# Operands and tokens of a non-local stage moved through scratch memory, in fewer and larger transfers

### What does this kernel compute?

```python
def _L1_conv_ref(x, Wg, bg, Wz, bz):
    b, c, h, w = x.shape                 # 32, 32, 32, 32
    n = h * w
    xf = x.reshape(b, c, n)
    g_x = jnp.einsum('bcn,oc->bno', xf, Wg) + bg
    theta = xf.transpose(0, 2, 1)
    f = jnp.einsum('bnc,bcm->bnm', theta, xf)
    f_div_C = jax.nn.softmax(f, axis=-1)
    y = jnp.einsum('bnm,bmo->bno', f_div_C, g_x)
    y = y.transpose(0, 2, 1).reshape(b, CI, h, w)
    W_y = jnp.einsum('oi,bihw->bohw', Wz, y) + bz[None, :, None, None]
    return W_y + x
```

### What does the change do?

The operands of images 0 and 2 are issued directly, the right operand by SyncE and the left by GpSimd, the high rows after the high split and the low rows after the low one. For images 1 and 3 the split is written to scratch memory in DRAM (three slots of high, one of low, so that both orders are three slots in a row) and read back, one transfer per operand. The tokens go through scratch as well, one write per half and one load per part instead of four. A store takes one or two transfers instead of four. `shift_row(0)` and `shift_row(1)` move ahead in SyncE's order, and the weights of the values move behind the next attention unit on GpSimd.

```diff
@@ -271,6 +271,7 @@
         n_ops = [sem(f"n_ops{i}") for i in range(QUAD)]
         n_c = [sem(f"n_c{u}") for u in range(HALVES * IMGS)]
         n_left = sem("n_left")
+        n_kept, n_tokens = [[sem(f"{n}{h}") for h in range(HALVES)] for n in ("n_kept", "n_tokens")]
         n_xq = [sem(f"n_xq{u}") for u in range(HALVES * IMGS)]
         n_out = [sem(f"n_out{n}") for n in range(2)]
 
@@ -1271,9 +1272,10 @@
             def max_scores(m):
                 i, s = divmod(m, 2 * BLOCKS)
                 if s == 0:
-                    pe.wait_ge(n_ops[i], OPERANDS if i != 2 else OPERANDS // 2)
-                    if i == 2:
-                        pe.wait_ge(n_left, OPERANDS // 2)
+                    pe.wait_ge(n_zero, 2 * IMGS)
+                    pe.wait_ge(n_ops[i], 16 * 2 if i % 2 else DIRECT // 2)
+                    if i % 2 == 0:
+                        pe.wait_ge(n_left, DIRECT // 2 * (i // 2 + 1))
                 if m < 2:
                     pe.wait_ge(a_red, 4 * TOTAL)
                 if m == THIRD_BANK_AT:
@@ -1374,7 +1376,7 @@
 
         def stored(u):
 
-            return 16 * QUAD * (u // 2)
+            return 16 * (1, 2)[u % 2] * (u // 2)
 
         def nl_vector(dve):
             def maxima(m):
@@ -1409,7 +1411,7 @@
                 dve.wait_ge(n_res, u)
                 nc.vector.tensor_tensor(tmp[:, u % 2, :], pnum, rcp[:, u % 2, :], ALU.mult).then_inc(n_tmp, 1)
                 dve.wait_ge(n_tmp, u + 1)
-                dve.wait_ge(n_xq[u], 16 * QUAD)
+                dve.wait_ge(n_xq[u], 16)
                 dve.wait_ge(n_out[u % 2], stored(u))
                 add_tokens(nc.vector, u).then_inc(n_res, 1)
 
@@ -1479,29 +1481,56 @@
                 after(pool, n_res, u - 1)
                 nc.gpsimd.tensor_tensor(tmp[:, u % 2, :], nd2[:, u % 2, 0:P], rcp[:, u % 2, :], ALU.mult).then_inc(n_tmp, 1)
                 pool.wait_ge(n_tmp, u + 1)
-                pool.wait_ge(n_xq[u], 16 * QUAD)
+                pool.wait_ge(n_xq[u], 16)
                 after(pool, n_out[u % 2], stored(u))
                 add_tokens(nc.gpsimd, u).then_inc(n_res, 1)
 
             for u in range(PARTS - 1):
                 finish(u)
 
-        OPERANDS = 12 * 16
+        DIRECT = 12 * 16
+        SLOTS = 4
         ROWS = P // SIDE
-
-        def operand_rows(queue, i, tiles, loaded):
+        split_rows = nc.dram_tensor("split_rows", [HALVES, SLOTS, 2, C, TOK], F32, kind="Internal").ap()
+        token_rows = nc.dram_tensor("token_rows", [HALVES, 2, C, TOK], F32, kind="Internal").ap()
+        LEFT = (lop, ((0, hi4), (2, hi4)), ((1, lo4),))
+        RIGHT_SIDE = (rop, ((0, hi4), (1, hi4)), ((2, lo4),))
+
+        def direct_rows(queue, i, side, loaded):
 
             h, j = divmod(i, 2)
-            for dst, parts in tiles:
-                for n, part in enumerate(parts):
+            dst, high, low = side
+            for arrived, parts in ((n_hi, high), (n_lo, low)):
+                queue.wait_ge(arrived, h + 1)
+                for n, part in parts:
                     for s in range(2):
                         r = slice(64 * s + C * j, 64 * s + C * j + C)
                         queue.dma_start(dst[C * n:C * n + C, i, s * HALF:(s + 1) * HALF].bitcast(F32),
                                         half_cols(part, h)[r].bitcast(F32)).then_inc(loaded, 16)
 
-        LEFT, RIGHT_SIDE = ((lop, (hi4, lo4, hi4)),), ((rop, (hi4, hi4, lo4)),)
-
         def nl_sync(sp):
+            def by_image(rows):
+
+                return rows.rearrange("j c (s t) -> s (j c) t", s=2)
+
+            def keep_high(h):
+                sp.wait_ge(n_hi, h + 1)
+                for slot in (0, 1, 3):
+                    sp.dma_start(by_image(split_rows[h, slot]), half_cols(hi4, h).bitcast(F32)).then_inc(n_kept[h], 16)
+
+            def keep_low(h):
+                sp.wait_ge(n_lo, h + 1)
+                sp.dma_start(by_image(split_rows[h, 2]), half_cols(lo4, h).bitcast(F32)).then_inc(n_kept[h], 16)
+
+            def keep_tokens(h):
+                sp.dma_start(by_image(token_rows[h]), half_cols(xb, h)).then_inc(n_tokens[h], 16)
+
+            def operands(i):
+                h, j = divmod(i, 2)
+                sp.wait_ge(n_kept[h], 16 * SLOTS)
+                for dst, first in ((lop, 1), (rop, 0)):
+                    sp.dma_start(dst[0:3 * C, i].bitcast(F32), split_rows[h, first:first + 3, j]).then_inc(n_ops[i], 16)
+
             def shift_row(u):
                 sp.wait_ge(n_cr, u + 1)
                 h = u % 2
@@ -1511,28 +1540,35 @@
             def beside(u):
 
                 (h, j), s = divmod(u // 2, 2), u % 2
-                r = slice(64 * s + C * j, 64 * s + C * j + C)
-                for q in range(QUAD):
-                    sp.dma_start(xq[C * q:C * q + C, u, :], half_cols(xb, h)[r, q * P:(q + 1) * P]).then_inc(n_xq[u], 16)
+                sp.wait_ge(n_tokens[h], 16)
+                sp.dma_start(xq[:, u, :], token_rows[h, j, :, s * HALF:(s + 1) * HALF].rearrange("c (q t) -> q c t", q=QUAD))\
+                    .then_inc(n_xq[u], 16)
 
             def store(u):
                 sp.wait_ge(n_res, u + 1)
-                for q in range(QUAD):
-                    y = (u % 2 * HALF // SIDE + ROWS * q + SHIFT) % SIDE
-                    sp.dma_start(out[u // 2, :, y:y + ROWS, :], res[C * q:C * q + C, u % 2]).then_inc(n_out[u % 2], 16)
-
-            sp.wait_ge(n_lo, 1)
-            sp.wait_ge(n_zero, 2 * IMGS)
-            for i in range(2):
-                operand_rows(sp, i, LEFT + RIGHT_SIDE, n_ops[i])
+                first, image = u % 2 * HALF // SIDE + SHIFT, out[u // 2]
+                whole = min(SIDE - first, HALF // SIDE) // ROWS
+                sp.dma_start(image[:, first:first + ROWS * whole, :].rearrange("c (q y) x -> q c (y x)", q=whole),
+                             res[0:C * whole, u % 2].rearrange("p y x -> p (y x)")).then_inc(n_out[u % 2], 16)
+                if whole < QUAD:
+                    sp.dma_start(image[:, 0:ROWS, :], res[C * whole:P, u % 2]).then_inc(n_out[u % 2], 16)
+
+            direct_rows(sp, 0, RIGHT_SIDE, n_ops[0])
+            keep_high(0)
+            keep_low(0)
+            operands(1)
+            keep_tokens(0)
+            shift_row(0)
             for u in range(PARTS // 2):
                 beside(u)
-            for u in range(3):
-                shift_row(u)
-            sp.wait_ge(n_lo, 2)
-            operand_rows(sp, 2, RIGHT_SIDE, n_ops[2])
+            shift_row(1)
+            direct_rows(sp, 2, RIGHT_SIDE, n_ops[2])
+            shift_row(2)
+            keep_high(1)
+            keep_low(1)
+            keep_tokens(1)
             shift_row(3)
-            operand_rows(sp, 3, LEFT + RIGHT_SIDE, n_ops[3])
+            operands(3)
             for u in range(PARTS // 2, PARTS):
                 beside(u)
             for u in range(PARTS):
@@ -1584,7 +1620,7 @@
             bias_rows(sp, 1, 1, right, RIGHT)
             nl_sync(sp)
             for n in range(2):
-                sp.wait_ge(n_out[n], 16 * QUAD * PARTS // 2)
+                sp.wait_ge(n_out[n], 16 * (1, 2)[n] * PARTS // 2)
 
         @block.gpsimd
         def _(pool):
@@ -1620,14 +1656,14 @@
                     pool.wait_ge(n_zero, 2 * IMGS)
                 elif u == TOTAL - 2:
                     split(pool, 0)
-                    pool.wait_ge(n_lo, 1)
+                    direct_rows(pool, 0, LEFT, n_left)
+                elif u == TOTAL - 1:
                     value_weights(pool)
                     pool.wait_ge(s_gw, 1)
 
             att_pool(pool, between)
             split(pool, 1)
-            pool.wait_ge(n_lo, 2)
-            operand_rows(pool, 2, LEFT, n_left)
+            direct_rows(pool, 2, LEFT, n_left)
             nl_pool(pool)
 
         @block.tensor
```

### Where does the old version spend its time?

The page is one execution under the profiler, slowest core; times in us unless marked ns, Lnnn a source line. Parts: engine busy times, 40 slices in busy tenths (PEclk is TensorE's granted clock), DMA queues, the critical chain, the costliest instruction groups (busy, mean ns, idle before and its releaser), DMA issues.

```text
span 283.6 us, 8148 instructions; the slowest of 8 cores (276.0 to 283.6 us)
## 1 busy us (share of the span) xinstructions
PE 223.8 (79%) x3234; PEld 123.6 (44%) x3234; DVE 157.1 (55%) x300; ACT 170.1 (60%) x417; POOL 110.3 (39%) x148
## 2 busy tenths in 40 slices
PE   1878999979886679889679884679899892199981
PEld 1346566654443535535445441444335461146430
DVE  2138788754844666635665752372666782068222
ACT  1365789857975575975766990322657681067780
POOL 5123678774672375396375462020024110011111
PEclk9975899999999799999999999595599998569997
DMA  7428000000033011000011003420004131100000
GB/s 162 122 55 209 1 5 3 2 2 2 3 76 76 2 37 39 5 2 2 2 38 42 3 0 86 103 55 21 2 0 99 31 96 28 28 14 7 10 14 19
DMA packets 8709, 10.68 MB, mean 38 GB/s; under 512 B 2336, under 2 KB 4544, under 8 KB 8672
## 3 DMA queue, kind: packets, MB, share of 16 engines
q1 hardware_dynamic: 8000, 8.98, 13.1%
q10 hardware_dynamic: 480, 0.79, 1.4%
q0 software_dynamic: 192, 0.39, 0.6%
HBM read 2.80 MB, written 0.52 MB: 12 GB/s over the span
## 4 chain that ended last, share of the span: by engine, by line
PE 58%; SPq 11%; ACT 11%; DVE 7%; issue 6%; DMA 4%; POOL 1%; ACTq 0%; DVEq 0%; POOLq 0%
PE ps L1267 9%; SPq L1499 6%; PE ps L664 5%; PE ps L634 5%; PE ps L1320 5%; PE ps L646 4%; PE ps L678 4%; SPq L1516 3%; PE ps L440 3%; PE ps L657 3%; DMA xa<-x_dram 2%; PE ps L684 2%; DVE m L1384 2%; PE ps L606 2%; PE ps L616 2%
## 5 line engine op out<-in xcount | busy, mean ns | idle before, releaser
L1016 POOL TENSOR_TENSOR kbx<-k,cst 64x1024 fp32r<-64x1024 f32 x29 | 57.1, 1968 | 44.9 <-ACT k L792 25.8
L1384 DVE TENSOR_REDUCE m<-ps 128x1 f32<-128x512 f32 x64 | 41.5, 679 | 43.6 <-PE ps L1267 43.6
L1267 PE MATMUL ps<-rop,lop 127*128 127x512 f32 (+1 forms) x128 | 45.9, 478 | 21.0 <-DMA rop<-cr 11.4
L943 DVE TENSOR_REDUCE mneg<-ps 128x8 f32<-128x512 f32 x64 | 41.9, 686 | 29.6 <-PE ps L634 29.4
L1466 ACT ACTIVATE ex<-ps 128x512 f32<-128x512 f32 x64 | 34.9, 601 | 20.5 <-PE ps L1267 20.4
L807 ACT ACTIVATE ex<-ps 128x512 f32<-128x512 f32 x64 | 33.9, 599 | 21.3 <-PE ps L664 21.2
L1267 PEld LDWEIGHTS ps<-rop,lop 127*128 127x128 f32 (+1 forms) x128 | 25.2, 216 | 38.8 <-DMA rop<-cr 11.9
L634 PE MATMUL ps<-kbx,qm 128*128 128x512 f32 x64 | 25.7, 474 | 7.2 <-ACT qm L801 3.8
L1480 POOL TENSOR_TENSOR tmp<-nd,rcp 128x128 f32<-128x128 f32 x7 | 3.2, 459 | 53.6 <-DVE rcp L1400 53.6
L935 DVE SCALAR_TENSOR_TENSOR qx<-ps,folds,cst 128x512 f32<-128x512 f32 x32 | 22.4, 742 | 0.1
L664 PE MATMUL ps<-bst,keyhot 128*128 128x512 f32 x64 | 21.6, 443 | 0.0
(11 more groups left out here) (138 smaller groups left out, 335.3 us busy)
## 6 DMA issues: line engine op xcount, KB each, us to landing
kbx<-byr SPq DMA_DIRECT2D x4, 256.0 KB, 3.6
kbx<-bmq SPq DMA_DIRECT2D x4, 256.0 KB, 3.2
kbx<-bmq SPq DMA_DIRECT2D x8, 128.0 KB, 2.5
rop<-hi SPq DMA_DIRECT2D x16, 64.0 KB, 2.0
lop<-hi SPq DMA_DIRECT2D x12, 64.0 KB, 2.0
xa<-x_dram ACTq DMA_DIRECT2D x4, 128.0 KB, 6.7
byk<-biases_dram SPq DMA_DIRECT2D x4, 128.0 KB, 6.1
rop<-lo SPq DMA_DIRECT2D x8, 64.0 KB, 2.0
```

Source lines behind the costliest of these rows:

```text
L943: nc.vector.tensor_reduce(mneg[:, u % 2, NH * t:NH * t + NH], ps[:, 2 + at % 2, :].rearrange("p (h m) -> p h m", h=NH), AX_X, ALU.max, neg ...
L1016: nc.gpsimd.tensor_tensor(pairs(kbx, b, a)[r], k32[r, b].unsqueeze(2).broadcast_to([64, 2, NH, WTOK]), head8[r].unsqueeze(1).unsqueeze(3). ...
L1267: return nc.tensor.matmul(out, lhs[:, i, nb * P:(nb + 1) * P], rhs[:, i, h * HALF:(h + 1) * HALF], start=True, stop=True)
L1384: nc.vector.tensor_reduce(m16[:, i % 2, nb, half:half + 1], max_bank(m), AX_X, ALU.max).then_inc(n_red, 1)
```

### How fast was the old version?

| | |
|---|---|
| time, median of 3 (lowest to highest) | 283.5 us (283.28 to 285.01) |
| the profiled execution: its own time | 285.35 us |
| its span, slowest core (all cores) | 283.6 us (276.0 to 283.6) |
| TensorE matmuls busy | 223.8 us (79%) |
| ScalarE / VectorE / GpSimd busy | 170.1 / 157.1 / 110.3 us |
| mean granted TensorE clock, slowest core | 0.904 |
| DMA, SyncE's queue | 8000 packets, 8.98 MB |
| operand rows, 64 KB each, issue to landing | 2.0 us |
| stage boundaries on the slowest core | first non-local score 179.4 us, last 275 us |

### What was predicted before the run?

TensorE sets the non-local stage's time but waits for SyncE's queue. Gains 4 + 1.6 + 11.4 + 2 + 0.8 = 19.8, less 1 for new waits and contention, take 283.5 to 264.7 us, range 260.0 to 270.0.

### What happened to the run time?

The kernel now needs 9.7% more time.

The changed kernel takes 311.89 us (310.84 to 313.41) against 284.25 us for the kernel before in the same session: ratio 1.097, 95% interval 1.089 to 1.105. It is 27.6 us slower where 18.8 us less was forecast. The profiled execution took 311.75 us.

A forecast was written before the change was run, and what follows sets the result against it.

The forecast's parts named there:

- That TensorE waits for SyncE's queue, and not for arithmetic: Non-local stage: TensorE stands still for SyncE's queue, 11.4 us for part 4's shift row and 8.0 us for operand rows.
- Image 0's operands on two queues, 3.5 to 4.5 us, and image 2's wait of 1.6 us: Start of non-local stage: TensorE starts near 175 us instead of 179.4, gaining 3.5 to 4.5; image 2's 1.6 us wait goes.
- The loads through scratch land well before images 1 and 3 are scored: Operands of images 1 and 3, read back from scratch, were to arrive well before their scores; no gain of its own.
- About 7 us of queue instead of 17.5, all before 230: Part 4: SyncE's 12 + 16 issues become 4 split writes, 1 token write, 2 loads and 4 token loads, all before 230.
- The wait of 11.4 us for the shift row of part 4 goes, and the clock comes back: Part 4: shift row lands before TensorE asks at 235.6, gain 11.4 us; some 2 us return from the clock fallen to 1.2 GHz.
- The last store, 0.8 us: End of the kernel: the last store takes two issues instead of four, gain 0.8 us.
- The rival for slower: SyncE stands waiting for its scratch writes, round trips 10 us or more, TensorE's waits grow to 23 us: 287 us, chance 0.02.

### Why was the prediction wrong?

The main cause of the 27.6 us: the writes to scratch ran on 2 of the 16 DMA engines and the loads of operands on 3, because the outermost dimension of their scratch side has size 2 or 3, and what SyncE issued behind them was late too. With each write cut into two of 64 rows the kernel took 272.82 us instead of 311.89. With each operand load cut into three of 32 rows as well it took 262.69, with more issues on the same queue. With each write cut by columns instead, into as many and as large pieces but with the 2 still outermost, it took 314.74.

- **That TensorE waits for SyncE's queue, and not for arithmetic**, held. TensorE's waits for operand and shift rows were 19.4 us in the kernel before and 49.0 in the changed kernel, 29.6 more for 27.6 us of time. With writes and loads cut only 2.5 us of them were left.
- **Image 0's operands on two queues, 3.5 to 4.5 us, and image 2's wait of 1.6 us**: right. In the changed kernel the first non-local score starts at 173.8 us, after a wait of 2.0 instead of 6.4. With no scratch at all, and the direct part kept, the kernel took 276.05 us. That is 7.8 us less than the 283.84 of the kernel before beside it, where these two terms gave 5.6 in the sum. The interval of the ratio, 0.966 to 0.985, is wide enough to hold 5.6 us, so no gain beyond the two terms is shown. The kernel before varies much from core to core: its slowest core had a granted clock of 0.58 between 190 and 200 us and 0.74 between 200 and 210 where another had 1.00, and spanned 6.2 us more than that core.
- **"The loads through scratch land well before images 1 and 3 are scored"**: this is the step that failed. It counted issues (0.6 us each), allowed the scratch writes at most 1 us of delay on image 0's rows, and had no term for the time that writes and loads take to land. The direct transfers of operands and tokens before have 32 rows outermost; these had 2 and 3. The four writes took until 194.9, 18.5 us after the issue of the last began, at 51 GB/s. The loads then kept image 1's first score until 209.5, when TensorE had stood for 17.8 us. Image 3's first score waited 3.3 us. By the Trainium skill, "DMA: Bandwidth & Descriptors", section "Why a DMA increments its semaphore by 16 and not by 1", a transfer runs on the largest number of engines up to 16 that divides the slowest dimension (sizes of 1 left aside) of both its sides. The trace agrees: the busy share of the 16 engines was 0.13 under the writes and 0.19 under the loads, and 2/16 is 0.125, 3/16 is 0.1875.
- **"About 7 us of queue instead of 17.5, all before 230"**: wrong for the same reason. With its engines backed up, one issue took 4 to 9 us instead of 0.6. Shift rows, 2 KB each, stood behind about a megabyte: row 0 took 17.4 us to land, and TensorE waited 18.1 us for row 3. With writes and loads cut, this half's 20 issues up to the token loads took 12.5 us of queue and nothing was late, so it was the time of the transfers that hurt and not the number of issues. By the Trainium skill, "DMA: Bandwidth & Descriptors", section "Queues, rings and completion order", each DMA engine takes up the pieces of one issuing engine's transfers in the order of its ring, though a later piece may finish before an earlier one. The late small rows agree with the order.
- **The wait of 11.4 us for the shift row of part 4 goes, and the clock comes back**: right as a mechanism once the transfers are spread: with writes and loads cut, no wait for a shift row is left, and the clock is 1.00 over 205 to 225 us. With no scratch at all the 11.4 us stay. In the changed kernel the wait was replaced by longer ones, in which the clock fell to 0.50, and the first scores behind the waits for shift rows again took 2.50 us for five.
- **The last store, 0.8 us**: nothing. From the last result in SBUF to the end of the span are 3.3 us in the changed kernel (306.7 to 310.0) and 3.3 before (280.3 to 283.6). The merged stores too have a small outermost size (4 or 3), but no run changes them alone, so why the two issues saved brought nothing stays open.
- **The rival for slower**, SyncE standing at the wait for its own writes with round trips of 10 us or more, had the right form but no reason for such round trips. It had the wrong weight, a chance of 0.02, and the wrong size: 23 us of waits and 287 us, where 49.0 us of waits and 311.89 were measured. The diff held what decides it, the order of the dimensions; the prediction priced issues and bytes only.

### What carries over to other kernels?

Before merging transfers into one, read the outermost size of both sides: here two issues with 64 rows outermost were far cheaper than one with 2 outermost (272.82 us against 311.89 for the kernel). To check it in a profile, compare the busy share of the 16 DMA engines, while a transfer is alone in flight, with n/16, where n is the number of engines that you suspect, and look for issues that take several us. A small urgent transfer must not stand behind a large one on few engines.

### What did the runs show of the hardware?

- Rate by spread: 2 engines moved 51 GB/s (25.5 each), 3 engines 76 (25.3 each); with writes and loads cut, 208 to 212 GB/s at a share of 0.80 to 0.87. That is 4 times the rate of 2 engines, not 8. It is no ceiling: other transfers were in flight too, and the pace of the queue, one issue of 128 KB per 0.62 us, comes to 211 GB/s by itself.
- Transfers on few engines hold up their issuer: the third 256 KB write took 3.58 us to be issued and the fourth 4.79, against about 0.6 each, and the small row behind the loads 8.73.
- Going through DRAM costs little in itself: with writes in row halves the loads were issued 1.8 us after the last write's issue ended.
